# Norm and router of the expert layer split between the end of the first attention and the experts

**Profile.** One profiled execution on the slowest core, in us unless ns is written; L12 is line 12 of the kernel. 1 busy time (PEld: TensorE's weight loads), 2 busy tenths in 40 slices (PEclk: granted clock), 3 DMA queues, 4 the chain that ended last, 5 costly groups with the idle time before them and its releaser, 6 DMA issues.

```text
span 920.1 us, 16207 instructions
## 1 busy us (share of the span) xinstructions
PE 879.8 (96%) x6172; PEld 402.0 (44%) x6172; DVE 643.0 (70%) x1129; ACT 589.5 (64%) x1019; POOL 85.8 (9%) x141
## 2 busy tenths in 40 slices
PE   5799999999999999899999999999999999999997
PEld 2122222232222222588888853333334633333496
DVE  6999999999999993475575566655555555555543
ACT  4078988888999999532243356766676266766722
POOL 1000000000000003023232301001100010000000
PEclk8579999999999999999999999999999999999999
DMA  2301011001100002011112824313500134000001
GB/s 57 41 2 28 15 19 25 2 2 25 20 3 21 18 2 96 1 35 35 53 35 58 120 36 70 55 14 55 78 5 1 36 54 50 1 1 1 1 1 46
DMA packets 33435, 28.05 MB, mean 30 GB/s; under 512 B 3856, under 2 KB 32976, under 8 KB 33360
## 3 DMA queue, kind: packets, MB, share of 16 engines
q1 hardware_dynamic: 29400, 23.42, 14.2%
q10 hardware_dynamic: 3960, 3.61, 2.5%
HBM read 9.52 MB, written 1.05 MB: 11 GB/s over the span
## 4 chain that ended last, share of the span: by engine, by line
PE 52%; ACT 2%; DVE 2%; issue 1%; DMA 1%; ACTq 0%; DVEq 0%
PE bank L1317 15%; PE pair L1045 9%; PE pair L1299 8%; PE bank L1057 6%; PE bank L1269 4%; PE bank L1326 4%; PE bank L1365 3%; PE bank L204 2%; PE bank L1597 1%; PE pair L1583 1%; ACT probs L1395 1%; DMA first_arena<-parts 1%; ACT work L1410 0%; DVE work L1646 0%; PE bank L310 0%
## 5 line engine op out<-in xcount | busy, mean ns | idle before, releaser
L816 DVE TENSOR_REDUCE tops<-pair 128x1 f32<-128x1024 f32 x256 | 295.7, 1219 | 8.9 <-PE pair L508 6.9
L701 ACT ACTIVATE probs<-bank 128x512 f32<-128x512 f32 x512 | 275.5, 595 | 30.8 <-PE bank L531 26.3
L1395 ACT ACTIVATE probs<-pair 128x1024 f32<-128x1024 f32 x192 | 151.1, 812 | 73.5 <-PE pair L1299 73.2
L540 PE MATMUL bank<-probs,v_op 128*32 128x256 f32 x2048 | 164.3, 393 | 5.1 <-ACT work L714 4.6
L1317 PE MATMUL bank<-probs,v_sb 128*64 128x512 f32 (+3 forms) x768 | 165.5, 511 | 0.0
L508 PE MATMUL pair<-k_op,first_arena 56*128 56x512 bf16 x480 | 149.0, 391 | 4.6 <-DVE tops L816 4.0
L531 PE MATMUL bank<-first_arena,k_op 59*128 59x512 bf16 x480 | 149.0, 382 | 1.7 <-DVE work L788 0.9
L1089 ACT ACTIVATE work<-pair 128x512 f32<-128x512 f32 x64 | 37.9, 599 | 99.0 <-PE pair L1045 92.3
L1483 DVE TENSOR_SCALAR probs<-probs 128x1024 f32<-128x1024 f32 (+3 forms) x160 | 84.7, 529 | 23.8 <-ACT probs L1395 23.0
L1045 PE MATMUL pair<-x_parts,w_parts 128*128 128x512 f32 x384 | 98.5, 405 | 1.1 <-DVE work L1124 1.1
L1478 DVE SCALAR_TENSOR_TENSOR probs<-probs,tri 128x256 f32<-128x256 f32 x128 | 54.7, 428 | 62.7 <-ACT probs L1395 61.0
(11 more groups left out here) (142 smaller groups left out, 765.5 us busy)
## 6 DMA issues: line engine op xcount, KB each, us to landing
second_arena<-parts SPq DMA_DIRECT2D x48, 128.0 KB, 4.3
first_arena<-parts SPq DMA_DIRECT2D x49, 64.0 KB
first_arena<-parts ACTq DMA_DIRECT2D x24, 128.0 KB, 4.8
first_arena<-parts SPq DMA_DIRECT2D x24, 128.0 KB, 4.4
w_up<-gate_w SPq DMA_DIRECT2D x16, 128.0 KB, 2.5
w_up<-up_w SPq DMA_DIRECT2D x16, 128.0 KB, 2.6
w_down<-down_w SPq DMA_DIRECT2D x16, 128.0 KB, 2.6
x<-x_in SPq DMA_DIRECT2D x4, 256.0 KB, 3.4
```

The source lines that it names most:

```text
L540: mm = nc.tensor.matmul(banks[2][32 * h:32 * h + 32, cols], v_op[:, tile, :], probs[:, 2 * (kt % 2) + h // 2, h % 2, cols], start=(kt == 0 ...
L701: nc.scalar.activation(probs[:, 2 * (kt % 2) + h // 2, h % 2, :], bank[:, :], ACT.Exp, scale=SCALE0 / COPIES0).then_inc(s_exp, 1)
L816: nc.vector.tensor_reduce(tops[:, u, t, h:h + 1], pair_banks[turn % 2][:, :, :], axis=AX.XY, op=ALU.max).then_inc(s_red, 1)
L1395: nc.scalar.activation(probs[:, i % 4, :, q0:CH], pair_banks[i % 2][:, :, q0:CH], ACT.Square, bias=1.0, scale=0.25).then_inc(s_square, 1)
```

**Timings so far.**

| what | value |
|---|---|
| time, median of 3 runs | 922.85 us (922.54 to 925.12) |
| the profiled execution's own time | 922.1 us |
| its span | 920.1 us |
| PE busy | 879.8 us, 96% of the span |
| DVE busy | 643.0 us, 70% |
| ACT busy | 589.5 us, 64% |
| chain that ended last | PE 52%, ACT 2%, DVE 2% (the rest is not put down to an engine or small) |

**Computes.**

```python
x = x + _L0_attn_ref(_layernorm(x, axis=-1), ...)       # 16 heads of 8 features, one shared key and value
# _L0_ffn_ref(_layernorm(x, axis=-1), ...):
logits = jnp.einsum('bsd,ed->bse', x, router_w) + router_b
probs = jax.nn.softmax(logits, axis=-1)
top_p, top_i = jax.lax.top_k(probs, TOP_K)              # 2 of 8
top_p = top_p / jnp.sum(top_p, axis=-1, keepdims=True)
combine = jnp.einsum('bsk,bske->bse', top_p, onehot)
h = jax.nn.silu(einsum('bsd,edf->ebsf', x, gate_w)) * einsum('bsd,edf->ebsf', x, up_w)
y = jnp.einsum('ebsf,efd->ebsd', h, down_w)             # all 8 experts for every token
out = jnp.einsum('ebsd,bse->bsd', y, combine)
```

**Patch.** The router becomes a class that can work on a part of the chunks. In the first attention, ACT computes the inverse deviations of chunks 0 to 2 in unit 14; PE transposes chunks 0 and 1 at the end of unit 14 and chunk 2 in unit 15, where the logits of the three chunks follow; DVE, not ACT, copies the transposed chunks out of the banks and runs the router's whole chain for them. PE issues the first gate products ahead of the transposes of the last unit's output. Chunk 3's norm, transposes, operands, logits and router chain are spread over steps 0 to 10 of the experts. ACT's table is then switched at steps 1 and 7 in place of step 1 alone. The core of the diff:

```diff
+    def scalar_rstd_several(self, act, c, n):
         nc, b = self.nc, self.b
-        s = slice(TPC * c, TPC * (c + 2))
-        act.wait_ge(self.moments, TPC * (c + 2))
-        nc.scalar.activation(b["logv"][:, s], b["mv"][:, s, 1], ACT.Ln, bias=b["eps"][:, 0:1]).then_inc(self.logv, 2)
-        act.wait_ge(self.logv, c + 2)
-        nc.scalar.activation(b["rstd"][:, s], b["logv"][:, s], ACT.Exp, scale=-0.5).then_inc(self.rstd, 2)
+        s = slice(TPC * c, TPC * (c + n))
+        act.wait_ge(self.moments, TPC * (c + n))
+        nc.scalar.activation(b["logv"][:, s], b["mv"][:, s, 1], ACT.Ln, bias=b["eps"][:, 0:1]).then_inc(self.logv, n)
+        act.wait_ge(self.logv, c + n)
+        nc.scalar.activation(b["rstd"][:, s], b["logv"][:, s], ACT.Exp, scale=-0.5).then_inc(self.rstd, n)
...
+    def vector_copy(self, dve, c, banks):
+        dve.wait_ge(self.turned, c + 1)
+        self.nc.vector.tensor_copy(self.b["xnT"][:, CH * c:CH * (c + 1)], banks[c % 2][:, :]).then_inc(self.done, 1)
...
+class Router:
...
+    PARTS = (range(0, CHUNKS - 1), range(CHUNKS - 1, CHUNKS))
...
+    def tensor(self, pe, part, c, bank):
+        pe.wait_ge(self.s_loaded, 32)
+        pe.wait_ge(self.norm.done, c + 1)
+        for t in range(TPC * c, TPC * (c + 1)):
+            at = EXPERTS * (t - self.tiles(part).start)
+            mm = self.nc.tensor.matmul(bank[:, at:at + EXPERTS], self.xnT[:, P * t:P * (t + 1)], self.weights[:],
+                                       start=True, stop=True)
+        mm.then_inc(self.s_logit, 1)
+    def scalar_exp(self, act, part):
+        s = self.tiles(part)
+        act.wait_ge(self.s_shift, part + 1)
+        self.nc.scalar.activation(self.small["prob"][:, s, :], self.small["logit"][:, s, :], ACT.Exp).then_inc(self.s_prob, 1)
...
+    def vector_shift(self, dve, part, bank):
+        v = self.nc.vector
+        small, narrow, wide, per_tile = self.views(part)
+        count = TPC * len(self.PARTS[part])
+        dve.wait_ge(self.s_logit, self.PARTS[part][-1] + 1)
+        self.chained(dve, v.tensor_tensor(small["logit"], bank[:, 0:count * EXPERTS].rearrange("p (t e) -> p t e", t=count),
+                                          per_tile(self.bias), ALU.add))
+        self.chained(dve, v.tensor_reduce(narrow["max"], small["logit"], axis=AX.X, op=ALU.max))
+        v.tensor_tensor(small["logit"], small["logit"], wide("max"), ALU.subtract).then_inc(self.s_shift, 1)
...
+    def vector_first(self, dve, part):
+        v = self.nc.vector
+        small, narrow, wide, per_tile = self.views(part)
+        dve.wait_ge(self.s_prob, part + 1)
+        dve.wait_ge(self.s_rank, EXPERTS)
+        self.chained(dve, v.tensor_reduce(narrow["sum"], small["prob"], axis=AX.X, op=ALU.add))
...
+    def vector_second(self, dve, part):
+        v = self.nc.vector
+        small, narrow, wide, per_tile = self.views(part)
+        self.chained(dve, v.scalar_tensor_tensor(out=small["rest"], in0=small["sel1"], scalar=-2.0, in1=small["prob"],
...
+    def vector_combine(self, dve, part):
+        v = self.nc.vector
+        small, narrow, wide, per_tile = self.views(part)
+        self.chained(dve, v.tensor_tensor(narrow["den"], narrow["p1"], narrow["p2"], ALU.add))
...
+        v.tensor_tensor(small["combine"], small["sel1"], wide("iden"), ALU.mult).then_inc(self.s_combine, 1)
+        dve.wait_ge(self.s_combine, part + 1)
...
-                mixture[2](pe)
+                mixture[2](pe, attention0[5])
...
-    NORM_TURNS, NORM_RSTDS = (3, 4, 6), (1, 2, 5)
+    NEXT_LOGITS = {1: 0, 2: 1, 3: 2}
+    NEXT_RSTD, NEXT_EXP = 5, 4
+    next_logits = pair_banks[1][:, 1, :]
...
-                if last and kt in NORM_TURNS:
-                    next_norm.tensor(pe, NORM_TURNS.index(kt), norm_banks)
+                if u == UNITS - 2 and kt == KT - 1:
+                    for c in range(2):
+                        next_norm.tensor(pe, c, norm_banks)
+                if last and kt == 1:
+                    next_norm.tensor(pe, 2, norm_banks)
+                if last and kt in NEXT_LOGITS:
+                    router.tensor(pe, 0, NEXT_LOGITS[kt], next_logits)
...
-        outputs(UNITS - 1)
+        pe.wait_ge(s_red, turn_of_output(UNITS - 2) + 1)
+    def tensor_last(pe):
+        pe.wait_ge(s_pvcopy, UNITS)
+        for t in range(TPC):
+            mm = nc.tensor.transpose(output_bank(UNITS - 1)[:, P * t:P * (t + 1)], pv_sb[:, P * t:P * (t + 1)], ident[:])
+        mm.then_inc(s_mx, 1)
...
-                if last and kt in NORM_RSTDS:
-                    next_norm.scalar_rstd(act, NORM_RSTDS.index(kt))
-                if last and kt in NORM_TURNS:
-                    next_norm.scalar_copy(act, NORM_TURNS.index(kt), norm_banks)
+                if u == UNITS - 2 and kt == NEXT_RSTD:
+                    next_norm.scalar_rstd_several(act, 0, CHUNKS - 1)
+                if last and kt == NEXT_EXP:
+                    router.scalar_exp(act, 0)
...
-        next_norm.scalar_rstd(act, CHUNKS - 1)
...
-        next_norm.vector(dve, 0)
-        next_norm.vector(dve, 1)
+        for c in range(CHUNKS - 1):
+            next_norm.statistics(dve, c)
+        for c in range(2):
+            next_norm.normalise(dve, c)
+        next_norm.vector_copy(dve, 0, norm_banks)
+        next_norm.normalise(dve, 2)
+        next_norm.vector_copy(dve, 1, norm_banks)
+        for c in range(2):
+            split_ops.vector_x(dve, c)
+        next_norm.vector_copy(dve, 2, norm_banks)
+        split_ops.vector_x(dve, 2)
         add_result(UNITS - 2)
-        split_ops.vector_x(dve, 0)
-        next_norm.vector(dve, 2)
-        split_ops.vector_x(dve, 1)
-        split_ops.vector_x(dve, 2)
+        router.vector_shift(dve, 0, next_logits)
+        router.vector_first(dve, 0)
+        router.vector_second(dve, 0)
+        router.vector_combine(dve, 0)
         add_result(UNITS - 1)
-        dve.wait_ge(s_added, UNITS)
-        next_norm.statistics(dve, CHUNKS - 1)
...
+    LAST_RSTD, LAST_NORMALISE, LAST_TURN, LAST_COPY, LAST_LOGITS, LAST_EXP = 1, 2, 3, 4, 5, 7
...
+            else:
+                pe.wait_ge(norm.done, CHUNKS - 1)
+                pe.wait_ge(router.s_shift, 1)
...
-                if k == 0 and f == 1:
-                    norm.tensor(pe, CHUNKS - 1, [None, banks[3]])
-                if k == 1 and f == 0:
-                    router_products(pe, range(TILES)).then_inc(s_logit, 1)
+                if k == 0 and f == 0:
+                    last_outputs(pe)
...
+            if k == LAST_TURN:
+                norm.tensor(pe, CHUNKS - 1, [None, banks[3]])
+            if k == LAST_LOGITS:
+                router.tensor(pe, 1, CHUNKS - 1, banks[2])
...
-                if k == 1 and f == 0:
-                    act.wait_ge(s_shift, 1)
-                    nc.scalar.preload_act_table_set(LN_EXP)
-                    nc.scalar.activation(small["prob"][:], small["logit"][:], ACT.Exp).then_inc(s_prob, 1)
-            if k == 0:
+            if k == LAST_RSTD:
+                nc.scalar.preload_act_table_set(LN_EXP)
+                norm.scalar_rstd(act, CHUNKS - 1)
...
+            if k == LAST_COPY:
                 norm.scalar_copy(act, CHUNKS - 1, [None, banks[3]])
+            if k == LAST_EXP:
+                nc.scalar.preload_act_table_set(LN_EXP)
+                router.scalar_exp(act, 1)
...
-        norm.normalise(dve, CHUNKS - 1)
         products(0)
...
-        product(1, 0)
...
-        for k in range(2):
-            accumulate(k)
-        products(3)
-        accumulate(2)
-        split.vector_x(dve, CHUNKS - 1)
-        for k in range(4, STEPS):
+        dve.wait_ge(s_results, UNITS)
+        norm.statistics(dve, CHUNKS - 1)
+        for k in range(1, STEPS):
             products(k)
             accumulate(k - 1)
+            if k == LAST_NORMALISE:
+                norm.normalise(dve, CHUNKS - 1)
+            if k == LAST_LOGITS:
+                split.vector_x(dve, CHUNKS - 1)
+            if k == LAST_LOGITS + 1:
+                router.vector_shift(dve, 1, banks[2])
+            if k == LAST_EXP + 1:
+                router.vector_first(dve, 1)
+            if k == LAST_EXP + 2:
+                router.vector_second(dve, 1)
+            if k == LAST_EXP + 3:
+                router.vector_combine(dve, 1)
...
```

More of the change, by code:

```diff
@@ L149, in vector_low, with __init__, tiles, gpsimd_rank @@
                                      ALU.subtract).then_inc(self.low, 1)
+class Router:
+    PARTS = (range(0, CHUNKS - 1), range(CHUNKS - 1, CHUNKS))
+    def __init__(self, nc, sem, sb, xnT, norm):
+        self.nc, self.xnT, self.norm = nc, xnT, norm
+        self.weights, self.bias = sb("rw_sb", [P, EXPERTS]), sb("rb_sb", [P, EXPERTS])
+        self.rank = sb("rank", [P, EXPERTS])
+        self.small = {n: sb(f"router_{n}", [P, TILES, EXPERTS]) for n in ("logit", "prob", "rest", "mark", "sel1", "sel2", "combine")}
+        self.narrow = {n: sb(f"router_{n}", [P, TILES]) for n in ("max", "sum", "inv", "p1", "p2", "first", "den", "iden")}
```

(75 more changed lines are left out.)

22 lines of the change are left out of this document (2 added, 20 removed).

**Forecast.** The prediction took ACT to bound unit 15 and the expert steps' slow start to cost time after it; 6.9 + 1.2 + 1.5 - 0.8 = 8.8 us saved gave 914.0 us, range 911.0 to 918.0.

**After the run.** Run time went down by 0.56%.

The changed kernel took 917.95 us (median of 5 runs, 917.47 to 918.10) against 922.56 us for the kernel before (median of 5, the three runs of the table ahead and two more): the ratio is 0.9944, with a 95% interval of 0.9933 to 0.9955, so 4.6 us faster. The profiled execution took 917.95 us with a span of 915.9 us, against 920.1 us.

The account below looks back on a forecast made before the run.

Parts of the forecast that it names:

- The experts' start: Step 0's gate products to step 4's: 26.3 us become 19.4 with what is added to them, 6.9 us saved.
- The first gates ahead of the last transposes: Hand-over to the experts: the first gates no longer wait for the 0.60 us eviction and its transposes, 1.2 us earlier.
- Unit 15: Last attention unit: ACT loses rstd and copies, PE gets 2.7 us of logits and probably becomes the bound; 1.5 us gained.
- ACT's second table switch and DVE's chains among the steps: Expert steps: ACT's second table switch and DVE's router chains there cost 0.8 us, set against the gains.

**Why the prediction was right in direction and too large.**

The forecast was 914.0 us with a range of 911.0 to 918.0; measured were 917.95 us, 4.6 us faster than before and not 8.8. That this lies inside the range, by 0.05 us, is luck: two of the five runs (918.08 and 918.10) lie above it.

**The main cause of the gain** is that PE goes from the attention's end into full expert steps almost without standing idle and without losing its clock. Step 0's gate products to step 4's took 26.3 us before and 17.9 us after. PE's waits in it fell from 3.2 us to 0.27, 1.6 us of slow work at the lower clock are gone, and 3.6 us of router logits left the stretch. (The logits take PE 2.9 us in unit 15 and 0.9 us in step 5 instead.) Two parts of the change bring this, and both are needed. With only chunk 3's norm put back ahead of the first silu the kernel took 923.18 us, no better than before: its statistics, rstd and normalisation run one behind the other on DVE and ACT, PE waited 2.09 and 1.09 us, and the granted clock fell to a mean of 0.57 over 5 us. With only the router of chunks 0 to 2 put back at step 1 it took 921.11 us.

**The experts' start, predicted -6.9 us, measured -7.4** (step 0's gates to step 6's, where chunk 3's moved logits are counted). The step was right: three steady steps, plus what stays, in place of 26.3 us. The clock is a part of it that I had named without a number of its own: before, the stretch from 390 to 395 us ran at a mean clock of 0.68, after it at 1.00.

**The first gates ahead of the last transposes, predicted -1.2 us, worth 0.5 us in the profile and nothing in the medians.** The gates do start 1.2 us earlier, but with the order alone put back the kernel took 917.98 us against 917.95. Of the 1.2 us, 0.4 are the transposes, which are only moved behind the first gates (the sum took back 0.7 for them in the steps), and 0.27 come back in the next wait, that of step 1's gates for the products on DVE. Without the early start PE runs 24 gates in a row, and two steps later 0.5 us of the 1.2 are left.

**Unit 15, predicted -1.5 us: this is the step that failed.** I let the inverse deviations (rstd) and copies that ACT is spared shorten the unit. I wrote that PE "probably becomes the bound" and halved ACT's 3.0 us for it, but did not add what PE's own new work costs, and the transposes at the end of unit 14 were named and given no number. In the two profiles the stretch from unit 14 (eviction of a result) to unit 15's first exponentials became 1.65 us longer. Of that, 1.04 us is ACT's wait behind the transposes, and most of the rest is the rstd pair, which now stands there and was counted as saved. Unit 15's exponentials from first start to last end became 1.0 us longer (355.63 to 376.41 before, 358.34 to 380.14 after). So 2.7 us were lost where 1.5 were to be won: 4.2 us of error, about as much as the whole miss. In unit 15 PE's scores and values keep pace with ACT's exponentials at 1.1 us for half a key tile, with nothing to spare. A group of logits took PE 0.99 us, and ACT then waited 1.01 us; ACT's four waits for PE, the one behind unit 14's transposes with them, came to 4.85 us. Three runs bear it out. With the three copies put back on ACT the time did not rise (917.47 us). Without the logits in unit 15 the way from unit 14 to step 0's gates was 2.6 us shorter. With the logits in small pieces between the scores it got longer, not shorter, though most of that was a fall of the clock.

**ACT's second table switch and DVE's chains among the steps, predicted +0.8 us, cost nothing that shows.** Behind step 1 of the changed kernel two table loads of 1.28 us with the rstd between them stand in ACT's idle time, and the gates of steps 2 and 3 start on time, each 4.57 us behind the step before; so do those of steps 7 to 9, beside the second switch (4.56 or 4.57 us). The Trainium skill, page "ScalarE: Activation LUTs", section "What ACT_TABLE_LOAD costs", gives 1,283 ns for the load, as the trace has it, and a drain of about 1,380 ns on top. The trace doesn't show that drain: the silu ahead ends at 388.64 us, the load starts at 388.65, the logarithm behind it at 389.95, so the switch took 1.30 us.

**Not in the sum at all:** a step of the experts became 4.57 us instead of 4.54, because the router's tiles were now allocated ahead of the split operands of the gate products. From step 6 to step 31 that and whatever else is in these 25 steps made 0.6 us. With the two allocations exchanged, and eight small memsets of GpSimd put later, a step took 4.52 us, and the 25 steps were 0.8 us shorter than in the changed kernel. Another 1.06 us of the profiles lies before 338 us of the span. It isn't settled how much of it is in the medians.

**What to carry to other kernels.**

Before moving work off a bound engine into the shadow of another stage, ask which engine has no slack there: two engines that keep pace with each other are both bounds. Work added to one lengthened the stage by nearly its full length here (three groups of logits on PE, 0.99 us each, by 2.6 us), and the other then stood idle, so that relieving it of three copies gave 0.2 us in that stage at most. At the hand-over between two stages it pays to clear every serial chain through other engines ahead of the first products, because PE's idle time can be paid a second time at a lower clock: with chunk 3's norm put back, 3.2 us of waits were followed by 2.7 us lost that way. An early start is worth only what is left of it after the next wait, so follow it for two or three steps before counting it.

**What the runs showed of the hardware.**

The granted clock fell from 1.00 (2.4 GHz) to 0.50 (1.2 GHz) in four kernels around the hand-over, and what PE did before differed. With chunk 3's norm put back it fell near 387.5 us and came back near 394.2; ahead of the fall PE had been busy for 1.22 of 3.50 us (384.0 to 387.5). In the kernel before it fell near 389.7 us, right behind 32 matmuls of 8 columns in a row, with waits of 0.67 and 1.09 us 5 to 8 us ahead of it. With the router put back it fell near 386.3 us, behind 24 such matmuls; the rows show a wait of 0.20 us ahead of them and none after. With logits scattered between the scores PE had been busy for 9.50 of the 9.50 us before 367.5 us, and yet the clock fell to 0.50 for 27.3 us, which cost most of that kernel's 12.7 us. In the changed kernel three groups of eight such matmuls passed without a fall. A busy time near 100% in the rows is then no assurance of the clock. What makes it fall behind such matmuls, and why the scattered form kept it down so long, stays open.

Where the operands of the gate products lay in the partition changed PE's pace: 283, 285 or 287 matmuls in the same 46 us at a granted clock of 1.00. By the sizes declared in the source, the operands lay 4,128 bytes per partition lower in the kernel before than in the changed one, and 4,192 bytes lower in the fastest; which property of the address matters was not tried.

The start of the program came in variants: the same eviction in unit 14 stood at 338.35 to 338.45 us in four of the eight profiles, at 339.00 in one, and at 339.28 to 339.46 in three. The code up to there was the same in six of them, the changed kernel among them, and these fell into both groups, so the difference needs no change of the code. The Trainium skill, page "TensorE: Matmul & The Clock Gate", section "What's actually happening", says that the number of slow matmuls at a kernel's start differs between runs of one kernel. No kernel was profiled twice here, but the traces are in line with it: among the six with the same code up to there, the first query projection (two matmuls of 512 columns) took 1.17 us in one and 1.91 us in the changed kernel. By the next query projection the changed kernel was 1.0 us behind the kernel before already (13.43 against 12.40 us). So a difference of 1 us between two single profiles may be the start's alone.
